# A gated cross-attention layer: another order of TensorE's period, bias and seed loads joined by piece, the first values copied on chip, the last seeds on VectorE

### Which function is being tuned?

```python
def _L0_xattn_ref(query, key, value, key_padding_mask, relative_bias, Wq, bq, Wk, bk, Wv, bv, Wo, bo):
    q = split_heads(query @ Wq.T + bq)          # 16 heads of width 16
    k = split_heads(key @ Wk.T + bk)
    v = split_heads(value @ Wv.T + bv)
    scores = einsum('bhqd,bhkd->bhqk', q, k) / sqrt(16) + relative_bias    # (1, 16, 512, 512)
    scores = where(key_padding_mask[:, None, None, :], scores, -inf)
    out = einsum('bhqk,bhkd->bhqd', softmax(scores), v)
    return merge_heads(out) @ Wo.T + bo

def _L0_ffn_ref(x, U1, V1, b1, U2, V2, b2):     # 256 -> 64 -> 1024 -> 64 -> 256
    return (gelu((x @ U1) @ V1 + b1) @ U2) @ V2 + b2

x = x + tanh(g_xattn) * _L0_xattn_ref(layernorm(x), ctx, ctx, mask, relative_bias, ...)
x = x + tanh(g_ffn) * _L0_ffn_ref(layernorm(x), ...)
```

### What does the change do?

- TensorE's period was: first plain scores, turned unit, turned unit, second plain scores, weighing, bias parts. It is now: turned unit, first plain scores, turned unit, weighing, second plain scores, bias parts.
- Biases and seeds have one semaphore for each piece in place of one for all pieces of a head; the seeds' loads move from the fifth unit of a step to the sixth and eighth units of the step before it, and the other loads of ScalarE's queue are spread anew.
- The stack loads of steps 0 and 1 and the odd bias load go from after or beside the projection stage onto ScalarE's queue within it.
- The first two value batches are loaded from DRAM except for the rows of the last two heads; those come out of o_sb by a copy on chip. The third batch's values and tokens are asked for ahead of the last store.
- The seeds from unit 243 on are copied by VectorE in place of ScalarE; ScalarE splits the first values in its place, and takes a Gelu of two unused columns once its exponentials are through.
- VectorE's work for the last periods is laid out anew around these seeds; the output projection of the first batch comes in two halves.

```diff
+FIRST_LOADS = 16 * 4
+LAST_ROWS = 6 * DH
...
+LATE_SEED = UNITS - AHEAD + 3
...
-        bias_in = [sem(f"bias_in{u}") for u in range(2)]
+        bias_in = [[sem(f"bias_in{u}_{t}") for t in range(TT)] for u in range(2)]
...
-        seed_in = [sem(f"seed_in{u}") for u in range(2)]
+        seed_in = [[sem(f"seed_in{u}_{t}") for t in range(SPLIT)] for u in range(2)]
...
-                if i in (5, 6):
-                    for z in range(2):
-                        for u in range(2):
-                            sp.wait_ge(parts_stored[z][u], 16 * 2)
-                    for s in range(2):
-                        load_stack(i - 5, s)
             store_m(0)
             load_m(0)
 
+            def place(b):
+                return b % HALF // 2, 2 * (b % 2) + b // HALF
+
             def load_values(i):
                 b, u = POST[i], i % 2
-                if i >= 2:
-                    sp.wait_ge(n_low, i - 1)
-                half, g = b % HALF // 2, 2 * (b % 2) + b // HALF
+                sp.wait_ge(n_low, i - 1)
+                half, g = place(b)
                 for j in range(J):
                     sp.dma_start(n_in[:, u, j, :], values_v[half, g, j, :, 0:DH]).then_inc(n_loaded[u], 16)
+
+
+            def load_first_values(u):
+                half, g = place(POST[u])
+                sp.dma_start(n_in[:, u, 0, :], values_v[half, g, 0, :, 0:DH]).then_inc(n_loaded[u], 16)
+                sp.dma_start(n_in[0:LAST_ROWS, u, 1, :], values_v[half, g, 1, 0:LAST_ROWS // DH, 0:DH]).then_inc(n_loaded[u], 16)
+
+            def copy_first_values(e):
+                sp.wait_ge(o_ready, e + 1)
+                at = LAST_ROWS + DH * (e % 2)
+                for u in range(2):
+                    g = place(POST[u])[1]
+                    sp.dma_start(n_in[at:at + DH, u, 1, :], o_sb[VW * g:VW * g + DH, e % 2, :]).then_inc(n_loaded[u], 16)
 
             def load_tokens(i):
...
                     store_values(e - 1)
-                if e == STEPS - 2:
+                if e == STEPS - 4:
                     for u in range(2):
-                        sp.wait_ge(o_stored[u], STORED * (STEPS // 2 - 1))
-                    for i in range(2):
-                        load_values(i)
+                        sp.wait_ge(o_stored[u], STORED * 13)
+                    sp.wait_ge(turn_in[0], TURN_LOADS * (H // 2))
+                    for u in range(2):
+                        load_first_values(u)
+            for u in range(2):
+                sp.wait_ge(o_stored[u], STORED * (STEPS // 2 - 1))
+            load_values(2)
+            load_tokens(2)
             store_values(STEPS - 1)
 
             for i in range(B + 1):
-                if i + 2 < B:
+                if 1 <= i < B - 2:
                     if i == 2:
                         for u in range(2):
...
                     load_x(i + 2)
+                if i in (5, 6):
+                    for z in range(2):
+                        for u in range(2):
+                            act.wait_ge(parts_stored[z][u], 16 * 2)
+                    load_stack(i - 5, 0)
                 if i + 1 < B:
                     ctx_parts(i + 1)
+                if i == 2:
+                    act.wait_ge(w_low, 4)
+                    for t in range(PIECES):
+                        act.dma_start(bias_q[:, 1, t], bias_v[1][:, t]).then_inc(bias_in[1][t], 16)
                 if i == 0:
                     weight_high(3, 3)
                     act.wait_ge(gates_in, 32)
...
                     act.wait_ge(bq_scaled, 1)
                 copy_values(i)
+                if i in (5, 6):
+                    load_stack(i - 5, 1)
...
 
             def load_bias(h, t):
-                act.wait_ge(biased, 16 * (last_step(h - 2) + 1))
-                act.dma_start(bias_q[:, h % 2, t], bias_v[h][:, t]).then_inc(bias_in[h % 2], 16)
+                act.wait_ge(biased, 16 * last_step(h - 2) + 4 * (t + 1))
+                act.dma_start(bias_q[:, h % 2, t], bias_v[h][:, t]).then_inc(bias_in[h % 2][t], 16)
 
             def load_seed(h, t):
                 if h >= 2:
-                    act.wait_ge(seeded, 4 * (last_step(h - 2) + 1))
-                act.dma_start(seed_t[:, h % 2, t], bias_tv[h][:, SPLIT + t]).then_inc(seed_in[h % 2], 16)
+                    act.wait_ge(seeded, 4 * last_step(h - 2) + 2 * (t + 1))
+                act.dma_start(seed_t[:, h % 2, t], bias_tv[h][:, SPLIT + t]).then_inc(seed_in[h % 2][t], 16)
...
             def load_ahead(e, r):
                 even, odd = 2 * (e // 4) + 2, 2 * (e // 4) + 3
                 if e + 3 < STEPS and r < 4:
                     load_key_stack(e + 3, r)
                 h = even if e % 4 == 3 else odd - 2
-                if e % 4 in (0, 3) and 1 < h < H:
-                    if r < 4:
-                        load_turn(h, r)
-                    if r == 4:
-                        for t in range(SPLIT):
-                            load_seed(h, t)
+                if e % 4 in (0, 3) and 1 < h < H and r < 4:
+                    load_turn(h, r)
                 if even < H:
-                    if e % 4 == 0 and r in (5, 6):
-                        load_raw(even, r - 5)
-                    if e % 4 == 1 and r < SPLIT:
-                        load_raw(odd, r)
-                    if e % 4 == 1 and 2 <= r < 2 + PIECES:
-                        load_bias(even, r - 2)
-                    if e % 4 == 2 and 2 <= r < 2 + PIECES:
-                        load_bias(odd, r - 2)
+                    if e % 4 == 0 and r >= 4:
+                        load_raw((even, odd)[r // 6], r % 2)
+                    if e % 4 == 1 and 1 <= r < 1 + PIECES:
+                        load_bias(even, r - 1)
+                    if e % 4 == 2 and 1 <= r < 1 + PIECES:
+                        load_bias(odd, r - 1)
+                    if e % 4 in (2, 3) and r in (5, 7):
+                        load_seed((even, odd)[e % 2], r // 7)
                 if e == STEPS - 2 and r == 1:
                     act.wait_ge(biased, 2 * UNITS)
...
             def seed(n):
                 h, kt = head(n // 8), ORDER[n % 8][0]
-                if n % 8 == 1 and half_of(n // 8) == 0:
-                    act.wait_ge(seed_in[h % 2], 16 * SPLIT * (h // 2 + 1))
+                if n % 4 == 1 and half_of(n // 8) == 0:
+                    act.wait_ge(seed_in[h % 2][kt - SPLIT], 16 * (h // 2 + 1))
                 if n >= 2:
                     act.wait_ge(exp_done, n - 1)
                 src = seed_t[:, h % 2, kt - SPLIT:kt - SPLIT + 1, :].broadcast_to([P, 2, S])
                 copy(ps[:, T_BANK + 2:T_BANK + 4, :], src).then_inc(seeded, 1)
 
-            act.wait_ge(w_low, 4)
-            for t in range(PIECES):
-                act.dma_start(bias_q[:, 1, t], bias_v[1][:, t]).then_inc(bias_in[1], 16)
+            def first_values():
+                act.wait_ge(n_loaded[0], FIRST_LOADS)
+                for j in range(J):
+                    ins = nc.scalar.activation(n_h[:, j, :], n_in[:, 0, j, :], ACT.Identity, bias=bv_col[:, j:j + 1])
+                ins.then_inc(n_high, 1)
+
...
-                load_query_stack(2, n)
-                load_key_stack(2, n)
+            for s in range(2):
+                load_stack(2, s)
...
@@ -746,13 +771,16 @@
                 load_turn(1, c)
             for n in range(UNITS):
                 exponentials(n)
-                if n % 2 and n + 2 < UNITS:
+                if n % 2 and n + 2 < LATE_SEED:
                     seed(n + 2)
                 load_ahead(n // 8, n % 8)
+                if n == UNITS - 8:
+                    first_values()
+            nc.scalar.activation(unused[:, :], gates[:, :], ACT.Gelu_apprx_tanh)
 
             def split_values(i):
                 u = i % 2
-                act.wait_ge(n_loaded[u], VALUE_LOADS * (i // 2 + 1))
+                act.wait_ge(n_loaded[u], FIRST_LOADS + VALUE_LOADS * (i // 2))
                 act.wait_ge(proj_done, i)
                 for j in range(J):
                     ins = nc.scalar.activation(n_h[:, j, :], n_in[:, u, j, :], ACT.Identity, bias=bv_col[:, j:j + 1])
...
-                if i % 8 == 0 and half_of(e) == 0:
-                    dve.wait_ge(bias_in[h % 2], 16 * PIECES * (h // 2 + 1))
+                if half_of(e) == 0 and pair == 0:
+                    dve.wait_ge(bias_in[h % 2][qt], 16 * (h // 2 + 1))
...
                 dve.wait_ge(o_scaled, e + 1)
                 if e >= 2:
                     dve.wait_ge(o_stored[e % 2], STORED * (e // 2))
+                if e >= STEPS - 2:
+                    for u in range(2):
+                        dve.wait_ge(n_loaded[u], FIRST_LOADS)
                 nc.vector.transpose(o_sb[:, e % 2, :], o_turned[:, :, :].rearrange("p k c -> p (k c)")).then_inc(o_ready, 1)
 
...
+            def seed(n):
+                h, kt = head(n // 8), ORDER[n % 8][0]
+                dve.wait_ge(seed_in[h % 2][kt - SPLIT], 16 * (h // 2 + 1))
+                dve.wait_ge(exp_done, n - 1)
```

(91 more changed lines are left out.)

### Where does the old version spend its time?

The page is one execution under the profiler, slowest core; times in us unless marked ns, Lnnn a source line. Parts: engine busy times, 40 slices in busy tenths (PEclk is TensorE's granted clock), DMA queues, the critical chain, the costliest instruction groups (busy, mean ns, idle before and its releaser), DMA issues.

```text
span 703.5 us, 12585 instructions
## 1 busy us (share of the span) xinstructions
PE 612.1 (87%) x4188; PEld 293.3 (42%) x4188; DVE 516.6 (73%) x1454; ACT 512.5 (73%) x597; POOL 219.8 (31%) x292
## 2 busy tenths in 40 slices
PE   8869984899889888888899988988988778999997
PEld 7658861233323223233233333332332355666654
DVE  4736658789968889888889888888986364665552
ACT  4647741599869888888889988988989735555543
POOL 5541130053035026116115215215200323344440
PEclk9979995599979999999999999999999989999999
DMA  6668998567866687677677677776753321344201
GB/s 208 212 219 294 346 332 276 138 175 181 193 200 160 162 217 195 155 205 183 175 209 191 178 212 176 191 202 181 195 137 79 129 83 53 102 111 117 61 31 60
DMA packets 80499, 121.74 MB, mean 173 GB/s; under 512 B 21545, under 2 KB 35241, under 8 KB 80434
## 3 DMA queue, kind: packets, MB, share of 16 engines
q10 hardware_dynamic: 37696, 66.08, 35.2%
q1 hardware_dynamic: 42610, 54.82, 26.2%
q0 software_dynamic: 128, 0.03, 0.0%
HBM read 78.39 MB, written 29.88 MB: 154 GB/s over the span
## 4 chain that ended last, share of the span: by engine, by line
PE 34%; DMA 18%; ACT 16%; issue 13%; DVE 10%; ACTq 5%; POOL 2%; SPq 1%; DVEq 0%; POOLq 0%
ACT p_sb L717 10%; DMA seed_t<-in_bias_turned_dram 7%; PE ps L1026 7%; PE ps L1137 5%; PE ps L1080 5%; PE ps L1200 5%; PE ps L1194 4%; DMA bias_q<-xattn_relative_bias_dram 4%; ACTq L671 3%; ACT ps L570 3%; DMA c_in<-in_ctx_dram 3%; PE ps L1112 3%; DVE late L866 2%; PE ps L1235 2%; PE ps L1124 2%
## 5 line engine op out<-in xcount | busy, mean ns | idle before, releaser
L866 DVE CUSTOM_DVE_ANT_0 late<-ps,bias_q 128x512 f32<-128x512 f32 x512 | 329.8, 685 | 58.7 <-PE ps L1080 34.1
L717 ACT ACTIVATE p_sb<-ps 128x1024 f32<-128x1024 f32 x256 | 253.3, 1019 | 46.7 <-PE ps L1124 28.6
L1080 PE MATMUL ps<-k_st,q_st 49*128 49x512 f32 x512 | 131.9, 512 | 29.1 <-DVE mx L866 24.7
L570 ACT ACTIVATE ps<-seed_t 128x1024 f32<-128x1024 f32 x128 | 131.7, 1029 | 28.6 <-issue 15.0
L1124 PE MATMUL ps<-q_st,k_st 51*128 51x512 f32 x512 | 109.4, 448 | 34.5 <-ACT ps L570 32.7
L1137 PE MATMUL ps<-p_sb,v_all 128*17 128x512 f32 x1024 | 137.0, 609 | 0.0
L1080 PEld LDWEIGHTS ps<-k_st,q_st 49*128 49x128 f32 x512 | 50.1, 192 | 119.8 <-DVE mx L866 99.2
L1124 PEld LDWEIGHTS ps<-q_st,k_st 51*128 51x128 f32 x512 | 49.1, 190 | 83.6 <-ACT ps L570 78.6
L1112 PE MATMUL ps<-turn,ident 96*32 96x512 bf16 x1024 | 81.7, 391 | 0.0
L492 POOL TENSOR_TENSOR o_turned<-o_turned,o_recip 128x256 f32<-128x256 f32 x32 | 20.3, 633 | 179.5 <-DVE o_recip L905 179.5
L1112 PEld LDWEIGHTS ps<-turn,ident 96*32 96x32 bf16 x1024 | 29.8, 99 | 82.1 <-issue 53.3
(11 more groups left out here) (114 smaller groups left out, 863.3 us busy)
## 6 DMA issues: line engine op xcount, KB each, us to landing
bias_q<-xattn_relative_bias_dram ACTq DMA_DIRECT2D x60, 256.0 KB, 4.9
qk_parts_dram<-even_parts SPq DMA_DIRECT2D x8, 1024.0 KB, 6.3
seed_t<-in_bias_turned_dram ACTq DMA_DIRECT2D x32, 256.0 KB, 4.8
values_dram<-o_sb SPq DMA_DIRECT2D x32, 256.0 KB, 3.7
q_st<-qk_parts_dram SPq DMA_DIRECT2D x62, 128.0 KB, 4.0
k_st<-qk_parts_dram ACTq DMA_DIRECT2D x60, 128.0 KB, 3.0
turn<-late ACTq DMA_DIRECT2D x32, 192.0 KB, 3.9
turn<-parts_even ACTq DMA_DIRECT2D x28, 192.0 KB, 4.1
```

Of the source, the lines that this page charges most:

```text
L570: return nc.scalar.activation(dst, src, ACT.Identity)
L717: nc.scalar.activation(p_sb[:, n % RING], ps[:, bank:bank + 2, :], ACT.Exp).then_inc(exp_done, 1)
L866: nc.vector.tensor_tensor_reduce(out=t_sb[:, s, :], in0=ps[:, score_bank(j), :], in1=bias_q[:, h % 2, qt, :], scale=1.0, scalar=LOWEST, op ...
L1080: nc.tensor.matmul(ps[:, score_bank(2 * i + s), :], q_st[at:at + ROWS_S, u, pair, qt * P:(qt + 1) * P], k_st[at:at + ROWS_S, u, pair, :], ...
```

### What were the times without the change?

| what | value |
|---|---|
| time, median of 3 runs | 705.58 us (705.15 to 707.27) |
| profiled execution: time, span | 705.6 us, 703.5 us |
| PE busy | 612.1 us (87%) |
| DVE busy | 516.6 us (73%) |
| ACT busy | 512.5 us (73%) |
| POOL busy | 219.8 us (31%) |
| of 50 us from 350 to 400 us: PE, DVE, ACT busy | 45.45, 44.97, 45.41 us |
| of 20 us from 540 to 560 us: PE, DVE, ACT busy | 14.13, 8.03, 15.89 us |
| DMA | 121.74 MB, mean 173 GB/s |
| DMA share of 60 us from 60 to 120 us | 1.00 |

### What was predicted before the run?

ScalarE was taken as the tightest engine over 128 periods (393 us), VectorE and TensorE following closely. The terms summed as 705.6 - 11 - 4 - 4 - 5 - 2 + 3 = 682.6 us; predicted 683 us, 8 times in 10 between 670 and 698.

### What happened to the run time?

The edit saved 3.1% of the run time.

The changed kernel takes 684.18 us (median of 4 runs, 679.94 to 691.93) against 705.41 us (705.15 to 707.27) for the kernel before: the ratio is 0.9686, with a 95% interval of 0.9648 to 0.9723. The medians lie 21.2 us apart. One execution of the changed kernel, 691.93 us, was in a slow state and is left out of the ratio; the median of the other three is 683.87 us. The profiled execution took 684.5 us, and its span is 682.7 us.

The account below looks back on a forecast made before the run.

Parts of the forecast that it names:

- The loads: Attention stage, 180 to 520 us: earlier seeds and waits by piece take 11 us off 15.5 us of seed and bias waits.
- TensorE's order: Attention stage: turned unit ahead of plain scores, weighing ahead of second scores; 4 us off ScalarE's 14.4 us wait for turned scores.
- The projection stage: Sixteen stack loads and early biases now come from ScalarE's queue, where the DMA is already full: 3 us back on.
- The end: After the attention body: 4 us off for the copy on chip, 5 for the third batch's load, 2 for seeds on VectorE.
- The first values' copy on chip: At the end, a short copy replaces a 5.11 us store and 4.91 us load; exponentials fill part: 4 us off.
- seeds on VectorE: At the end, seven seeds of 1.03 us go to idle VectorE, with TensorE close behind: 2 us off.
- The third batch's load asked for earlier: Before the first Gelu, the 5.53 us load is asked for before the last store: 5 us off.
- The other side: Score matmuls reach VectorE later, starving it 0.1 us more a period; stack loads delay projections 8 us: near 712 us; slower 0.08.

### Why was the prediction right, and where a step of it missed?

The main cause of the measured outcome is that the loads of the seeds (the biases that ScalarE copies into PSUM ahead of the turned scores of odd units) now come in time. In the kernel before, ScalarE waited 8.7 us for them between 180 and 520 us. With the new places and joins of the seeds alone, put into the kernel before, the time fell from 707.0 to 697.8 us (ratio 0.9862, interval 0.9777 to 0.9947), and with those of seeds, biases and the other loads of that queue from 704.1 to 693.5 us (0.9844, 0.9774 to 0.9914): 11 of the 21 us of the whole change. Whether the earlier place or the wait by piece does it was not run apart; at the new place the load can only wait by piece.

**The loads, predicted 11 us of 15.5 us of waits: right in size, 11.0 us measured, but not in its parts.** The forecast took two thirds of the waits' length, of ScalarE's 8.7 us for seeds and VectorE's 6.8 us for biases alike. The seeds alone gave 9.8 us by the ratio, more than the whole of their waits, and the biases with the other loads some 1 us more, within the intervals; with the seeds alone changed, VectorE still waited 9.4 us for biases. So that the sum of 11 came out is in part luck. One thing not seen is that a seed wait can also cost TensorE's clock. At 197 us ScalarE had waited 2.36 us, TensorE had sat idle 2.42 us, and the granted clock fell to 0.50 (1.2 GHz) for the slice of 200 to 205 us. With the new loads it stayed at 1.00 there. But it was one wait of eight: behind another, of 1.98 us with 2.04 us of idle time on TensorE, the clock stayed at 1.00. How much of the timed gain the clock makes is not shown.

**TensorE's order, predicted 4 us: 5 to 9 us on top of the new loads, and not told from nothing without them.** The changed kernel with the old order took 689.6 us (0.9799 of the kernel before) against 684.2 and 685.1 for the changed kernel in other sets of runs (0.9686 and 0.9668), and against 682.0 for the changed kernel with its last seeds on ScalarE in the same set; the kernel before with the new order alone stood at 0.9981 (0.9933 to 1.0028). The reason given was half right. TensorE's wait for seeds between two turned units went from 15.7 to 6.0 us, since plain scores now lie between them. ScalarE's wait for turned scores, from which the 4 us were read, was 14.4 us before and 10.6 us with the order alone, but 12.7 and 16.9 us in two traces of the changed kernel, so it does not carry the gain. Whether the two parts give more together is open: by the medians the order gave 3 us alone (0.2% by the ratio, within the interval) and 5 or more on top of the loads, but in the traces the stretch from the first exponential to the last plain scores shrank by 6.2 us with the order alone (in the fastest of its executions) and by 13.3 us with the loads alone, which is more than the 15.7 us of both.

**The projection stage, predicted to lose 3 us: it lost 0.5 us.** That stage was said to be hurt by 16 stack loads and the early bias on ScalarE's queue. The first exponential began at 129.0 us before, 129.5 and 126.3 us in two profiles of the changed kernel. Over all traces it began at 128.4 to 131.7 us with the loads at the old places and at 126.3 to 131.0 us with them at the new, so no loss is shown, though the DMA share between 60 and 120 us is 0.90 to 1.04 in slices of 30 us, before and after.

**The end, predicted 11 us in three terms: 5.6 us measured.** This is the step that missed.
- "The first values' copy on chip 4 us, and seeds on VectorE 2 us": together 1.8 us, from the last plain scores (29.1 us) to the first residual (27.3 us), and even that is not clear: this piece took 27.3 to 29.5 us in the four traces with the end as before, and 27.3, 27.4 and 28.9 us in the three with the whole end changed. The round trip through DRAM did go, but VectorE now did its casts of the feed-forward weights between the seeds. The cast of V1 took 2.85 us beside an addition on GpSimd, TensorE waited 2.70 us for the seed behind it, and the clock was 0.66 in the 5 us that followed. With the last seeds back on ScalarE the cast took 0.69 us and this piece 25.4 in place of 27.3 us; so in the traces the seeds on VectorE cost 1.9 us rather than gave 2, and what is left of the end's changes gave 3.7 us (29.1 to 25.4), near the 4 us forecast for the copy. That rests on one trace against three, so it is a lean, not a proof. The timed runs (0.9688 against 0.9686 and 0.9668) don't separate the two.
- "The third batch's load asked for earlier, 5 us": 2.3 us from the first residual to the first Gelu (18.1 to 18.6 us in the four traces with the old end, 16.0 to 16.2 us in the four with the new), and most of 1.5 us behind it. The load is off the chain, and in its place stand 30 matmuls of the second batch's projection and the rank product, 6.18 us at a granted clock of 0.60 to 1.00 where the same 30 take 4.46 us later. They had run in the load's shadow before. A wait of 5.53 us was taken as the gain, but the next thing behind it was only 2.3 us shorter.
- The last 1.5 us came between the first Gelu and the end, and the forecast had no term for it. It goes with the clock behind the same load: in the kernel before, TensorE had been idle for 2.27 us, the granted clock was 0.66 in the 5 us from the first Gelu, and the first eight matmuls there took 3.64 us in place of 2.20. With the load gone from the chain the clock is 1.00 there. The two traces with the loads of the attention stage alone changed have the same low clock (0.66) and the same time to the end (121.4 and 121.6 us); the one with the order alone had 1.57 us of idle time, a clock of 1.00 and 120.1 us. So the load was worth 3.7 us or so where 5 were booked.

**The sum** of 682.6 us came out near 684.2 us in part by luck: by the pieces of the two profiles the end gave 5.4 us less than booked, the projection stage lost 2.5 us less, and the stretch between gave 0.7 us more (15.7 for 15), so the misses nearly cancel.

**The other side**, plain scores that reach VectorE later: VectorE does wait longer with the new order (26.8 us after against 22.8 before), but its other waits, which the trace had put to the maxima on GpSimd, went from 13.4 to 1.4 us, and those on biases from 6.8 us to none. In all it is idle less.

### What carries over to other kernels?

Where a stage's engines are each busy nine tenths, look first for loads that come at the change of a buffer and are joined as a whole: one semaphore a piece and a place five to seven units of work earlier (a step has eight) gave 11 us here, with no instruction less. When a wait is to be taken out, price it by the next thing that stands behind it on the chain, which gave 2.3 us for a wait of 5.5, and look at what the clock did behind the wait, which gave 1.4 us more. Before work moves to an "idle" engine, look at what stands ahead of it in that engine's own program, and at what GpSimd does at that time.

### What did the runs show of the hardware?

- VectorE's cast of 128x1024 float32 from SBUF to SBUF took 0.69 us ahead of GpSimd's additions (in five traces, at 544.6 us in the kernel before and at 527.24 us with the last seeds on ScalarE among them), and 2.85, 2.86 and 2.85 us in three traces in which GpSimd's additions of 2.37 us each ran beside it. In one of them the two additions ran from 528.54 to 533.29 us and the cast from 530.99 to 533.84 us: it ended 0.55 us after they did. Copies of the same size to PSUM (1.22 to 1.23 us) did not grow, the one at 528.69 us beside the same addition among them. The Trainium skill (SBUF — State Buffer, section "SBUF: two separate sides") says that VectorE in a two-port mode and GpSimd share a pair of ports as an exclusive lock, held for a whole instruction, while the other is blocked. The trace agrees with that rule: the cast begins some 0.1 us behind the start of the second addition and ends 0.55 us behind its end, somewhat under the 0.69 us of the cast alone. That the cast ran in such a mode no row shows.
- Falls of the granted clock to 1.2 GHz within the stage came behind idle times of TensorE of very different length: 2.42 us (kernel before, 198 us), 0.99 and 2.70 us (changed kernel, 333 and 535 us), 1.56, 1.10 and 2.71 us (a second profile of the changed kernel, 227, 284 and 538 us), 1.19 us (the kernel before with TensorE's new order, 370 us) and 1.57 us (the kernel before with the seeds' new loads, 473 us, behind a bias load that was 2.02 us late). Idle times of 1.73 and 2.04 us (kernel before, 236 and 257 us) and of 2.70 us (the changed kernel with TensorE's old order, 542 us) left it at 1.00. So the length of the one idle time does not decide it, and what does is not shown. The first two falls of the changed kernel's second profile go with 6.5 us on the stretch to the last plain scores. Executions of one kernel differ by more than that here (682.32 to 689.2 us for the changed one in its second set), and such falls are a part of it: the mean granted clock of the kernel before was 0.965 in its shortest execution of a set (696.13 us) and 0.945 in the longest (712.87 us).
- One issue of a DMA on ScalarE's queue took 1.93 us where its neighbours took 0.60, and held up the exponential behind it by 1.58 us. It was no accident of that execution: the third of the same four issues took 1.25 to 1.93 us in all four traces with TensorE's new order, in which it began 1.27 or 1.28 us after the second, and 0.70 or 0.71 us in the four with the old order, in which 1.7 to 2.7 us lay between them. What delayed it the traces don't tell.
